# A recommendation tower with one-hot lookups: the products of a pair of batch tiles are run inside the next pair's lookups

**Trace summary.** How to read it: one execution, slowest core, us unless ns; L and a number is a source line. 1 busy time by engine, 2 the same in 40 slices (tenths; PEclk the granted TensorE clock), 3 DMA queues, 4 the chain that set the end, 5 groups by cost and what they waited for, 6 DMA issues and landing times.

```text
span 388.0 us, 15063 instructions
## 1 busy us (share of the span) xinstructions
PE 344.6 (89%) x6312; PEld 317.7 (82%) x6312; DVE 263.9 (68%) x771; ACT 171.8 (44%) x247; POOL 260.9 (67%) x280
## 2 busy tenths in 40 slices
PE   0647675599998999999999999999999999999986
PEld 0646564599977998799979998899879997899876
DVE  2949993398925995399827993599629992697031
ACT  2237830165514653266415562466417561455332
POOL 6777777777777777777777777777777777750000
PEclk9969997599999999999999999999999999999999
DMA  6599962322223242232223232223223222410000
GB/s 165 133 233 223 232 143 57 86 58 61 80 59 90 55 85 53 58 88 61 76 56 90 52 85 54 63 79 84 55 55 89 57 81 54 88 42 0 0 0 3
DMA packets 27052, 30.87 MB, mean 80 GB/s; under 512 B 10181, under 2 KB 21061, under 8 KB 27034
## 3 DMA queue, kind: packets, MB, share of 16 engines
q0 software_dynamic: 8704, 17.84, 17.6%
q1 hardware_dynamic: 6698, 8.01, 8.8%
q10 hardware_dynamic: 11632, 4.76, 5.9%
HBM read 30.55 MB, written 0.05 MB: 79 GB/s over the span
## 4 chain that ended last, share of the span: by engine, by line
PE 81%; DVE 6%; DMA 5%; issue 4%; SPq 2%; ACT 1%
PE xb L481 39%; PE gb L502 14%; PE mb L523 9%; PE tb L489 8%; PE mb L532 7%; DVE onehot L276 4%; DMA raw<-tbl 3%; DVE tab L259 2%; DMA ids_u<-ids 2%; PE mb L514 1%; SPq L185 1%; PE xb L594 1%; PE mb L542 1%; DMA ids<-ids_t 1%; PE mb L618 1%
## 5 line engine op out<-in xcount | busy, mean ns | idle before, releaser
L238 POOL DMA_INDIRECT rows<-tbl,idx x272 | 260.1, 956 | 84.3 <-issue 78.0
L276 DVE TENSOR_SCALAR onehot<-idb,rown 125x256 fp32r<-125x256 uint16 x688 | 213.9, 387 | 3.5 <-PE xb L481 3.2
L481 PE MATMUL xb<-onehot,tab 125*128 125x256 f32 x1408 | 192.5, 292 | 17.1 <-DVE onehot L276 17.1
L481 PEld LDWEIGHTS xb<-onehot,tab 125*128 125x128 f32 x1408 | 177.8, 195 | 19.9 <-issue 17.3
L341 ACT ACTIVATE emb<-tb 128x384 f32<-128x384 f32 (+1 forms) x80 | 88.1, 1101 | 34.8 <-PE tb L489 34.0
L333 ACT ACTIVATE emb<-xb 128x256 f32<-128x256 f32 x80 | 55.9, 699 | 66.8 <-PE xb L481 66.3
L285 DVE STREAM_TRANSPOSE zrow<-gb 128x864 f32<-128x864 f32 x16 | 17.3, 1083 | 93.2 <-PE gb L502 93.2
L502 PEld LDWEIGHTS gb<-emb 128*32 128x32 f32 x4096 | 46.4, 111 | 27.6 <-issue 22.2
L502 PE MATMUL gb<-emb 128*32 128x27 f32 x4096 | 55.8, 197 | 12.3 <-issue 7.4
L489 PE MATMUL tb<-ident,rows 128*128 128x128 f32 x272 | 45.0, 281 | 10.0 <-DMA rows<-tbl,idx 7.0
L489 PEld LDWEIGHTS tb<-ident,rows 128*128 128x128 f32 x272 | 32.7, 144 | 10.6 <-DMA rows<-tbl,idx 7.2
(11 more groups left out here) (44 smaller groups left out, 61.5 us busy)
## 6 DMA issues: line engine op xcount, KB each, us to landing
idb<-ids_u ACTq DMA_DIRECT2D x14, 320.0 KB
rows<-tbl,idx POOLq DMA_INDIRECT x272, 2.5
raw<-tbl SPq DMA_DIRECT2D x4, 448.0 KB
raw<-tbl SPq DMA_DIRECT2D x3, 560.0 KB
h<-tbl SPq DMA_DIRECT2D x2, 448.0 KB
h<-tbl SPq DMA_DIRECT2D x1, 560.0 KB
w1s<-w SPq DMA_DIRECT2D x1, 512.0 KB, 7.8
w2s<-w SPq DMA_DIRECT2D x1, 512.0 KB
```

What stands on the lines that cost most here:

```text
L238: pool.indirect_dma_start(out=rows[s][:, j, :], out_offset=None, in_=tables[f][:, :], in_offset=bass.IndirectOffsetOnAxis(ap=idx[s][:, f:f ...
L276: ins = dve.tensor_scalar(onehot[slot][:, i, :], these, rown[:, tcol[KT[f]] + t:tcol[KT[f]] + t + 1], None, ALU.is_equal)
L481: ins = pe.matmul(bank[:, 0:PAIR], tab[f][:, part, t, :], onehot[slot][:, i, :], start=(t == 0 and part == 0), stop=(t == KT[f] - 1 and pa ...
```

**Starting point.**

- time, median of 3 (lowest to highest): 393.35 us (393.15 to 393.39)
- profiled execution: its time, its span: 389.8 us, 388.0 us
- busy share of the span: PE, DVE, POOL, ACT: 89%, 68%, 67%, 44%
- mean granted TensorE clock: 0.969
- chain that ended last: PE, DVE, DMA, issue: 81%, 6%, 5%, 4%
- PE time from one pair's first transposes to the next's, mean of three: 43.64 us (74.57 to 205.50 us)
- 16 lookup matmuls in the steady part, on PE: 2.16 us
- a group of three transposes to the next start on PE, steady part: 0.25 to 0.33 us
- copy of transposed rows to emb on ACT, mean of one: 1101 ns
- turn of gb to zrow on DVE, mean of one: 1083 ns

**Task.**

```python
e = jnp.stack([tbl_0[ids[:, 0]], ..., tbl_26[ids[:, 26]]], axis=1)      # 2048 x 27 x 128
interactions = jnp.einsum('bnd,bmd->bnm', e, e)
i, j = jnp.triu_indices(27, k=1)
z = interactions[:, i, j]                                              # 2048 x 351
h = jnp.concatenate([z, dense_ctx], axis=1)                            # 2048 x 367
h = jnp.maximum(h @ W_top1 + b_top1, 0.0)                              # 512
h = jnp.maximum(h @ W_top2 + b_top2, 0.0)                              # 256
y = h @ W_top3
```

**Modification.** The products of pair p-1 run in eight pieces (four per tile) inside step p, each after half a lookup of one of the first four tables. The last group of transposes of pair p-1 goes there too. Lookups 0 and 1, 2 and 3, 4 and 5, 6 and 7 each share a PSUM bank and are copied together; 8 and 9 stay alone. The layers of pair p-1 are spread over the lookups 6 to 9. VectorE makes the one-hot blocks of tables 2 to 5 around the packing of pair p-1, and ScalarE's copies follow the same order. The last pair's products come after the loop. Table 3 is loaded before the wait for the stored 16-bit ids, and table 4 between their two loads.

```diff
--- before.py
+++ after.py
@@ -37,6 +37,14 @@
 RING = 5
 KH = KMAX // 2
 
+
+
+SHARE = [(0, 1), (2, 3), (4, 5), (6, 7), (8,), (9,)]
+NS = len(SHARE)
+SHARE_OF = {f: j for j, fs in enumerate(SHARE) for f in fs}
+
+PIECES = 4
+
 GS = P // 4
 YC = PAIR // 4
 GP = 32
@@ -77,7 +85,7 @@
     return (2 * f + half) % RING
 
 
-assert 2 * NOH % RING == 0 and NOH % 2 == 0
+assert 2 * NOH % RING == 0 and len(SHARE_OF) == NOH and NS % 2 == 0
 
 
 def dlrm_tower(nc, ids, ids_t, ids_u, dense, tables, w1, b1, w2, b2, w3, out):
@@ -202,10 +210,12 @@
             load_table(1)
             load_ids(0, 1)
             load_table(2)
+            load_table(3)
             sp.wait_ge(s_idsu, 16)
             load_onehot_ids(EARLY, IDA, s_idb[0])
+            load_table(4)
             load_onehot_ids(IDA, NOH, s_idb[1])
-            for f in range(3, 8):
+            for f in range(5, 8):
                 load_table(f)
             load_next_ids(0, 0)
             for f in range(8, NOH):
@@ -293,14 +303,17 @@
                 dve.tensor_copy(zin[s][:, 0:NZ].rearrange("p (a k) -> p a k", a=NF), diagonal).then_inc(s_z, 1)
 
             def step(p, last):
+                make_onehot(p, 2)
+                make_onehot(p, 3)
+                pack_inputs(p - 1, 0)
+                make_onehot(p, 4)
+                make_onehot(p, 5)
+                pack_inputs(p - 1, 1)
+                for f in range(6, NOH):
+                    make_onehot(p, f)
                 if not last:
                     make_onehot(p + 1, 0)
                     make_onehot(p + 1, 1)
-                pack_inputs(p, 0)
-                pack_inputs(p, 1)
-                if not last:
-                    for f in range(2, NOH):
-                        make_onehot(p + 1, f)
 
             for s in range(2):
                 dve.memset(zin[s][:, NIN:KC * P], 0.0).then_inc(s_zero, 1)
@@ -313,10 +326,14 @@
                 if f == 0:
                     dve.wait_ge(s_rown, 1)
                 make_onehot(0, f)
-            step(0, False)
-            with dve.Fori(1, NPAIR - 1) as p:
+            make_onehot(1, 0)
+            make_onehot(1, 1)
+            step(1, False)
+            with dve.Fori(2, NPAIR - 1) as p:
                 step(p, False)
             step(NPAIR - 1, True)
+            pack_inputs(NPAIR - 1, 0)
+            pack_inputs(NPAIR - 1, 1)
 
             for c in (1, 3):
                 dve.wait_ge(s_l, 4 + c)
@@ -326,12 +343,13 @@
 
         @block.scalar
         def _(act):
-            def copy_lookup(p, f):
-                act.wait_ge(s_used, lookup_number(p, f) * 2 + 2)
-                if f == 0:
+            def copy_lookups(p, j):
+                a, n = SHARE[j][0], len(SHARE[j])
+                act.wait_ge(s_used, lookup_number(p, a + n - 1) * 2 + 2)
+                if j == 0:
                     wait(act, s_g, p * 2)
-                act.activation(emb_w[:, :, NG + f, :], xb[f % 2][:, 0:PAIR].rearrange("p (s b) -> p s b", s=2),
-                               ACT.Copy).then_inc(s_xf, 1)
+                act.activation(emb_w[:, :, NG + a:NG + a + n, :].rearrange("p s f b -> p f s b"),
+                               xb[j % 2][:, 0:n * PAIR].rearrange("p (f s b) -> p f s b", f=n, s=2), ACT.Copy).then_inc(s_xf, 1)
 
             def copy_transposed(p, s, g):
                 act.wait_ge(s_t, group(p, s, g) + 1)
@@ -389,45 +407,41 @@
                         round_table(f + 2)
                     if f > 0:
                         copy_transposed(0, (f - 1) // TG, (f - 1) % TG)
-                    copy_lookup(0, f)
+                    if f == SHARE[SHARE_OF[f]][-1]:
+                        copy_lookups(0, SHARE_OF[f])
                     if f == IDA + 2:
                         load_next_ids(1, 0)
-                copy_transposed(0, 1, TG - 1)
 
                 act.wait_ge(s_rest, NOH)
 
             def step(p, last):
                 load_next_ids(p, 1)
+                copy_transposed(p - 1, 1, 4)
                 copy_transposed(p, 0, 0)
-                copy_lookup(p, 0)
+                copy_lookups(p, 0)
                 copy_inputs(p - 1, 0)
                 load_dense(p, 0)
                 copy_transposed(p, 0, 1)
-                copy_lookup(p, 1)
+                copy_lookups(p, 1)
                 copy_inputs(p - 1, 1)
                 load_dense(p, 1)
                 copy_transposed(p, 0, 2)
-                copy_lookup(p, 2)
+                copy_lookups(p, 2)
                 copy_transposed(p, 0, 3)
-                copy_lookup(p, 3)
+                if not last:
+                    load_next_ids(p + 1, 0)
                 copy_layer(p - 1, 0)
                 copy_transposed(p, 0, 4)
-                copy_lookup(p, 4)
-                copy_lookup(p, 5)
-                if not last:
-                    load_next_ids(p + 1, 0)
+                copy_layer(p - 1, 1)
                 copy_transposed(p, 1, 0)
-                copy_lookup(p, 6)
+                copy_lookups(p, 3)
                 copy_transposed(p, 1, 1)
-                copy_lookup(p, 7)
+                copy_lookups(p, 4)
+                copy_layer(p - 1, 2)
                 copy_transposed(p, 1, 2)
-                copy_lookup(p, 8)
+                copy_lookups(p, 5)
+                copy_layer(p - 1, 3)
                 copy_transposed(p, 1, 3)
-                copy_lookup(p, 9)
-                copy_transposed(p, 1, 4)
-                copy_layer(p - 1, 1)
-                copy_layer(p - 1, 2)
-                copy_layer(p - 1, 3)
 
             def copy_tile_layer1(c, s):
                 src = xb[c // 2][:, c % 2 * P:c % 2 * P + P] if s == 0 else lb[c]
@@ -443,6 +457,7 @@
                 step(p, False)
             q = NPAIR - 1
             step(q, True)
+            copy_transposed(q, 1, 4)
             copy_inputs(q, 0)
             for u in range(2):
                 act.wait_ge(s_l, u + 1)
@@ -464,23 +479,29 @@
 
         @block.tensor
         def _(pe):
-            def lookup(p, f):
-                n = lookup_number(p, f)
-                bank = xb[f % 2]
-                if isinstance(p, int) and p == 0:
-                    pe.wait_ge(s_round, f + 1)
-                    pe.wait_ge(s_rest, f + 1)
-
-                wait(pe, s_xf, n - 1)
-                for half in range(2):
-                    pe.wait_ge(s_oh, n * 2 + (half + 1))
-                    slot = block_slot(f, half)
-                    for i in range(KT[f] // 2):
-                        t = half * (KT[f] // 2) + i
-                        for part in range(PARTS):
-                            ins = pe.matmul(bank[:, 0:PAIR], tab[f][:, part, t, :], onehot[slot][:, i, :],
-                                            start=(t == 0 and part == 0), stop=(t == KT[f] - 1 and part == PARTS - 1))
-                    ins.then_inc(s_used, 1)
+            def lookup(p, f, half):
+                n, j = lookup_number(p, f), SHARE_OF[f]
+                at = SHARE[j].index(f) * PAIR
+                dst = xb[j % 2][:, at:at + PAIR]
+                if half == 0:
+                    if isinstance(p, int) and p == 0:
+                        pe.wait_ge(s_round, f + 1)
+                        pe.wait_ge(s_rest, f + 1)
+                    if at == 0:
+
+                        wait(pe, s_xf, p * NS + (j - 1))
+                pe.wait_ge(s_oh, n * 2 + (half + 1))
+                slot = block_slot(f, half)
+                for i in range(KT[f] // 2):
+                    t = half * (KT[f] // 2) + i
+                    for part in range(PARTS):
+                        ins = pe.matmul(dst, tab[f][:, part, t, :], onehot[slot][:, i, :],
+                                        start=(t == 0 and part == 0), stop=(t == KT[f] - 1 and part == PARTS - 1))
+                ins.then_inc(s_used, 1)
+
+            def lookup_all(p, f):
+                lookup(p, f, 0)
+                lookup(p, f, 1)
 
             def transpose_rows(p, s, g):
                 pe.wait_ge(s_rows[s][g], gathered(p, g))
@@ -489,19 +510,21 @@
                     ins = pe.transpose(tb[(s * TG + g) % 2][:, j * P:j * P + P], rows[s][:, AT[g] + j, :], ident[:, :])
                 ins.then_inc(s_t, 1)
 
-            def gram_products(p, s, half=None):
-                if half != 1:
+            def gram_products(p, s, piece):
+                if piece == 0:
                     pe.wait_ge(s_tf, group(p, s, TG))
                     if s == 0:
-                        pe.wait_ge(s_xf, lookup_number(p, NOH))
-
-                    wait(pe, s_zt, p * 2 + s)
-                for g in range(GS) if half is None else range(half * GS // 2, (half + 1) * GS // 2):
+
+                        pe.wait_ge(s_xf, p * NS + NS)
+                    else:
+
+                        pe.wait_ge(s_zt, p * 2 + 1)
+                for g in range(piece * GS // PIECES, (piece + 1) * GS // PIECES):
                     for q in range(4):
                         at = (GS * q + g) * NF
```

(63 more changed lines are left out.)

**Predicted.** The prediction took TensorE to bound the steady part. Start 8, loads 3 and steady 1 us gained, less 2 us at the end, summed to 10 us gained: 393.35 to about 383 us, range 374 to 390.

**Effect.** Change in run time: +18.2%.

| | before | changed |
|---|---|---|
| time, median (lowest to highest) | 393.25 us (391.62 to 393.39) | 463.85 us (463.38 to 466.34) |
| ratio, 95% interval | | 1.182 (1.178 to 1.187) |
| profiled execution: its time, its span | 389.8 us, 388.0 us | 464.27 us, 462.1 us |
| mean granted TensorE clock | 0.969 | 0.904 |
| PE busy | 344.6 us | 370.6 us |

What follows compares the result with a forecast made beforehand.

Steps and rivals of the forecast that it cites:

- its first one: Steady part: TensorE bounds it, busy 39.40 of 40 us, products and lookups unchanged; only start, end and smoothness can move.
- Its strongest way to slower: Seven steps stall some 2 us at the shared bank, or eight matmul-size switches cost more; start stalls stay: 397 us; slower 0.08.
- Start: Between first and second pair's lookups: ready lookups fill waits for copies, clock falls less; 8 us gained of at most 12.
- Loads: VectorE's 5.35 us wait before splitting table 3 shrinks by 3 us, as its load no longer waits for stored ids.
- Steady part: Six pairs: smoother half-size product pieces against exposed waits for the shared bank's copy; net 1 us gained.
- the 3 us assumed: Steady part: half-size product pieces behind slow lookups may recover about 0.5 us a pair, over six pairs.
- the 1.8 us assumed: Steady part: copy of lookups 0 and 1's shared bank, only partly covered by transposes, loses 0.3 us a pair.
- The reason given for the gain: Steady part: a block of 128 products, 1.81 us amid gathers and 1.29 us after, looks limited by arrival of instructions.
- End: Last pair's products no longer mix with its predecessor's layers; gb's turn (1.08 us) and a copy stand exposed: 2 us lost.

**Why the prediction was wrong.**

The main cause of the measured outcome is where TensorE's loop lies in its instruction memory, not the turned order of work. In the changed kernel the loop of 1,621 instructions begins twelve instructions ahead of a border between blocks of 256 and touches eight blocks, where the loop before touched seven. The loop is fetched anew in each step: 67 packets of 16 KB instead of 13, 51 us of waits for issue in six steps, and some 16 us more (lookups, products and transposes 214.6 us together, instead of 198.2 us in the same order with the loop at another place), which go with matmuls at a granted clock of 0.50 behind these waits. With 24 idle instructions put ahead of the loop alone, the changed kernel took 392.9 us instead of 463.9 us; with three put there, which leave it in eight blocks, 461.7 us (one run). With eight instructions fewer ahead of its loop, the kernel before took 438.5 us (one run) instead of 391.2 us.

The step of the prediction that failed is its first one: that, TensorE being busy 39.40 us of 40 in the steady part and its products and lookups there staying the same, only the start, the end and the smoothness of the order could move. It took the arrival of the loop's instructions for given. The page before had the hint: 13 instruction packets of 256 instructions each are 3,328, and TensorE's whole compiled program has 3,316, so the loop was fetched once and then stayed; and the stall of 3.68 us one matmul ahead of the loop marks a border exactly there. Its strongest way to slower, 397 us by stalls of some 2 us a step at the shared bank or by the switches between small and large matmuls, named another mechanism. Once the loop stays in memory that one does show, in a like size: the shared bank costs 0.5 us a step and the lookups, now cut by the products, 1.4 us more. It is no part of the 71 us that the place of the loop costs.

The Trainium skill, page "Runtime: NRT & Kernel Launch", section "Instruction fetch mechanics", states a memory of 128 KiB for TensorE, 2,048 instructions in blocks of 16 KiB. The traces agree: packets of 16 KB, a loop in seven blocks that stays and one in eight that doesn't. The section also states that blocks are prefetched in sequence, and that a taken branch to a block outside the current window of two has to wait for its fetch. Of this the traces show the wait, 3.1 to 3.5 us as the refetched loop turns, but not the window of two: from 180 to 371 us the loop of the kernel before turned over seven blocks without one instruction packet. The same section calls the cost of crossing a block mostly hidden, and that doesn't hold here: the loop's second block cost another 3.4 to 5.9 us in each step.

The sum itself was wrong too, as the changed kernel shows once its loop stays in memory. It then takes 0.45% more than before (392.9 beside 391.2 us, interval 0.2 to 0.7%), where 10 us of gain were forecast. By the trace of the changed kernel with the 24 instructions ahead of its loop (span 391.7 us, before 388.0 us), term by term:

- Start, 8 us of gain forecast: about right. The third layer of the loop's first step comes 14.4 us earlier (102.21 instead of 116.64 us); 5.4 us of it are three blocks of products of 1.8 us that the new order has still to do, so 9.0 us are gained. This includes the loads, for which the prediction had 3 us beside the 8.
- Loads, 3 us forecast, nothing measured. Table 3 is split 5.3 us earlier than with the old order of loads, as foreseen. But VectorE then stood 5.7 us for the next pair's ids, which ScalarE issues in its order behind a copy that waited for TensorE, and TensorE had waited for the gathers (3.93 us). The second pair's first lookup begins only 1.6 us earlier (56.85 instead of 58.44 us), and a longer wait for issue behind it (2.43 instead of 0.23 us) takes that back. With the old order of loads put back in the changed kernel, moved by the 24 instructions, the time was 392.2 us beside 392.9 us.
- Steady part, 1 us of gain forecast, 3.7 us lost (258.3 instead of 254.6 us for six steps). The pieces of products did run better than the blocks, by 5.2 us, more than the 3 us assumed, and the wait for the shared bank cost 2.9 us, more than the 1.8 us assumed. The reason given for the gain, that a block of products is limited by the arrival of instructions, isn't borne out: blocks in the kernel before took 1.8 us from 180 to 340 us too, where no instruction packet arrived. What was left out: lookups cut in halves take longer. Eight of their matmuls take 1.15 us to the next piece's start where half of an uncut lookup takes 1.00 us. All lookups together took 8.2 us more in six steps and the transposes 3.6 us more; the layers gave 3.5 us back, and 2.2 us of waits for issue are gone.
- End, 2 us lost forecast, 9 us measured (31.2 instead of 16.8 us from the last third layer on, less the 5.4 us of moved products). The two tiles' products now stand behind the loop as code that has not yet been fetched: 2.6 and 1.8 us of waits for issue, 1.0 us for a copy, and the layer behind them, mostly at half clock, 4.7 instead of 2.8 us. Two groups of transposes (0.6 and 0.9 us) have moved there too. With 124 of 128 of these products per tile left out of this kernel, it took 381.3 us, and their stretch 10.5 us less, for 6.0 us of work. What brings the half clock here was not isolated; it stayed without the products.

So 9.0 us gained at the start, 3.7 and 9.0 us lost after it: 391.7 instead of 388.0 us. This split is read from one trace of each kernel.

**What to carry to other kernels.**

Where an engine's loop is long, count its instructions and see how many blocks of instruction memory it touches before trusting a comparison of two orders: a few instructions ahead of the loop can be worth more than the order. The signs are cheap to read: instruction packets that grow with the number of steps, and waits for issue that stand at the same instruction of each step, also in the middle of matmuls that wait for nothing. Code moved out of a loop to behind it costs its fetch as well: here 4.4 us of waits for issue for 512 small matmuls, which used up their instructions faster than these arrived.

**What the runs showed of the hardware.**

- A loop of 1,615 or 1,621 instructions on TensorE stayed in its instruction memory where it touched seven blocks of 256 (no instruction packet from 180 to 371 us in the kernel before, none from 102 to 360 us in the changed kernel with 24 instructions put ahead of its loop). It was fetched again where it touched eight (nine packets a step in the changed kernel, two and seven in turn in the kernel before with eight instructions fewer).
- 256 instructions of products, two per matmul, take about 1.4 to 1.8 us (64 matmuls in 0.69 to 0.91 us from start to start, inside the loop). Behind the loop, where five packets of code arrive while it runs, the products stood 2.6 and 1.8 us for issue: the code didn't arrive at the rate at which it runs.
- The products' rate isn't fixed: blocks of 128 matmuls took 1.8 us within the steps and 1.29 us in the last one, after the gathers had ended; why is not shown. Cut in pieces of 64 behind half a lookup they took 0.69 to 0.91 us, 12% less in sum.
